# Neighbourhood attention: the order of ScalarE's work in the dilated stage, and how many taps of a 5x5 convolution TensorE takes

**Profiler page.** One profiled execution on the slowest core, in us unless ns is written; L12 is line 12 of the kernel. 1 busy time (PEld: TensorE's weight loads), 2 busy tenths in 40 slices (PEclk: granted clock), 3 DMA queues, 4 the chain that ended last, 5 costly groups with the idle time before them and its releaser, 6 DMA issues. The chain is left out here.

```text
span 1608.3 us, 17310 instructions; the slowest of 8 cores (1565.9 to 1608.3 us)
## 1 busy us (share of the span) xinstructions
PE 1263.1 (79%) x5014; PEld 569.8 (35%) x5014; DVE 1294.6 (80%) x1467; ACT 855.7 (53%) x2284; POOL 1027.8 (64%) x700
## 2 busy tenths in 40 slices
PE   6999999997867778767776776777677767689877
PEld 3466444443323233223332322233222323233442
DVE  8567444354889999999999999999999999946557
ACT  0677433363355646565564555556555564445556
POOL 4122322101099999999999999999999999900000
PEclk9999955588978998999898889989989898999987
DMA  6300000000153333333332432443343344110000
GB/s 166 70 17 2 2 2 2 1 1 31 25 170 110 98 110 104 110 114 94 115 112 96 114 112 97 100 118 106 107 113 98 112 92 114 58 30 0 0 1 30
DMA packets 63500, 118.73 MB, mean 74 GB/s; under 512 B 4010, under 2 KB 61674, under 8 KB 62782
## 3 DMA queue, kind: packets, MB, share of 16 engines
q1 hardware_dynamic: 63406, 117.63, 25.9%
HBM read 110.66 MB, written 2.81 MB: 71 GB/s over the span
## 5 line engine op out<-in xcount | busy, mean ns | idle before, releaser
L1063 PE MATMUL PS<-Bb,WP 128*128 128x448 f32 x1344 | 642.5, 628 | 277.2 <-POOL Bb L1151 230.5
L1142 POOL TENSOR_TENSOR Bb<-DU,BR 128x896 f32<-128x896 f32 x336 | 693.6, 2094 | 1.5 <-DMA BR<-bc_rows 1.4
L1063 PEld LDWEIGHTS PS<-Bb,WP 128*128 128x128 f32 x1344 | 277.1, 217 | 639.7 <-POOL Bb L1151 281.6
L1188 DVE TENSOR_TENSOR_SCAN PS<-PS,Bb 128x898 f32<-128x898 f32 x231 | 466.5, 2020 | 4.9 <-ACT PS L1115 4.9
L1115 ACT ACTIVATE PS<-DL,Aneg 128x449 f32<-128x449 f32 x672 | 399.4, 625 | 0.0
L1194 DVE TENSOR_TENSOR Bb<-PS,CR 128x896 f32<-128x896 f32 x231 | 251.5, 1089 | 18.8
L1151 POOL TENSOR_TENSOR Bb<-Bb,CR 128x896 f32<-128x896 f32 x105 | 202.8, 1931 | 41.5 <-ACT hc L1091 30.3
L1188 DVE TENSOR_TENSOR_SCAN Bb<-PS,Bb 128x898 f32<-128x898 f32 x105 | 211.8, 2017 | 0.1
L1091 ACT ACTIVATE hc<-PS 128x2 f32<-128x2 f32 x198 | 33.8, 170 | 295.1 <-DVE Bb L1194 294.7
L1097 ACT ACTIVATE Bb<-hc 128x2 f32<-128x2 f32 x336 | 67.0, 199 | 66.0 <-DVE Bb L1194 58.0
L470 POOL COPY RB_again<-rinv_again 100x96 f32<-100x96 f32 x36 | 9.5, 264 | 111.3 <-DVE rinv_again L643 111.3
(11 more groups left out here) (274 smaller groups left out, 1749.6 us busy)
## 6 DMA issues: line engine op xcount, KB each, us to landing
BR<-bc_rows SPq DMA_DIRECT2D x112, 448.0 KB, 4.8
CR<-bc_rows SPq DMA_DIRECT2D x112, 448.0 KB, 4.0
VR_turned<-Vp SPq DMA_DIRECT2D x6, 544.5 KB, 9.0
M<-in_masks_dram SPq DMA_DIRECT2D x1, 1715.0 KB, 16.9
WP<-in_packed_dram SPq DMA_DIRECT2D x1, 1562.0 KB, 17.8
VR_turned<-in_x_dram SPq DMA_DIRECT2D x1, 1176.0 KB, 10.7
xg_save<-XG SPq DMA_DIRECT2D x1, 1176.0 KB, 6.3
XG_again<-xg_save SPq DMA_DIRECT2D x1, 1176.0 KB, 7.2
```

Source lines behind the costliest of these rows:

```text
L1063: ins = pe.matmul(PS[0:128, Y_BANKS[k], 0:SW], w("ident"), Bb[n % N_BB][:, j, 1:], start=(first and j == 0), stop=(g == NGN - 1 and j == G ...
L1142: pool.tensor_tensor(Bb[n % N_BB][:, :, 1:], DU[:, slot:slot + 1, :].broadcast_to([128, GN, SW]), BR[:, j % N_ROWS, :, :], ALU.mult).then_ ...
L1188: dve.tensor_tensor_scan(b if on_pool(n) else a, a, b, 0.0, ALU.mult, ALU.add).then_inc(scanned, 1)
```

**Starting point.**

| | us |
|---|---|
| time, median of 3 runs | 1618.12 (1609.63 to 1626.87) |
| time of the profiled execution | 1610.32 |
| span of its slowest core (core 3), granted clock 0.878 | 1608.3 |
| span of core 7, granted clock 0.873 | 1602.6 |
| spans of the six other cores, granted clock 0.908 to 0.913 | 1565.9 to 1574.3 |
| TensorE busy, of core 3's span | 1263.1 (79%) |
| VectorE busy | 1294.6 (80%) |
| ScalarE busy | 855.7 (53%) |
| GpSimd busy | 1027.8 (64%) |

**Computes.**

```python
def _na(q, k, v, kern, dil):                  # neighbourhood attention
    ih, iw = _na_idx(Hh, kern, dil), _na_idx(Ww, kern, dil)
    kn = k[:, :, ih, :, :][:, :, :, :, iw, :]
    attn = einsum('bnhwc,bnhxwyc->bnhwxy', q, kn)
    a = softmax(attn over x, y)
    vn = v[:, :, ih, :, :][:, :, :, :, iw, :]
    return einsum('bnhwxy,bnhxwyc->bnhwc', a, vn)

lepe = _dw(qkv[:, 2 * c:], lepe_w, lepe_b, 2) # depthwise 5x5: 25 taps a channel
v = _na(q, k, v, 7, 1)                        # first stage
v = _na(q, k, v, 9, 6)                        # dilated stage
res = v as (b, c, h, w) + lepe
x = x + _conv1x1(res, op_w, op_b)             # 96 channels, 56 x 56
```

**Patch.** Three things change. In the dilated stage ScalarE's exponentials of tile n are issued ahead of its copies for tiles n-1 and n-2, as in the first stage. TensorE takes 15 taps in place of 18, in five rounds a row block, so that each tile has one round where every fifth had two. VectorE takes 5 taps a row block in each stage, in place of 4 and 3.

```diff
 POS_PE = (5, 6, 7, 8)
-LEPE_FIRST, LEPE_SECOND, LEPE_ROUNDS = 4, 3, 6
+LEPE_FIRST, LEPE_SECOND, LEPE_ROUNDS = 5, 5, 5
 LEPE_PE = LEPE_FIRST + LEPE_SECOND
...
                     for n in range(T + 2):
-                        if which == 2 and 1 <= n <= T:
-                            keep(n - 1)
-                        if which == 2 and n >= 2:
-                            keep_r(n - 2)
                         if n < T:
                             exponentials(n)
-                        if which == 1 and 1 <= n <= T:
+                        if 1 <= n <= T:
                             keep(n - 1)
-                        if which == 1 and n >= 2:
+                        if n >= 2:
                             keep_r(n - 2)
```

**After the run.** Change in run time: +1.1%.

The changed kernel takes 1611.34 us (median of 20 runs, 1607.11 to 1630.61); the kernel before, timed beside it, 1612.26 us (20 runs, 1582.59 to 1636.19). The medians are 0.9 us apart. The ratio of the two is 1.0108 with a 95% interval of 1.0055 to 1.0161. It stands above one although the medians agree because the comparison leaves out every run more than 1.5% above its kernel's shortest one, and before had one unusually short run of 1582.59 us, so that only that run and 1604.96 were left on its side. By the medians nothing moved; what the changed kernel lacks is the rare run of 1583 us.

A forecast was written before the change was run, and what follows sets the result against it. The slowest core was taken to set the time, bound by TensorE's own work at half clock in the dilated stage: 1618.1 - 11.8 (rounds) + 1 (first-stage taps) = 1607; forecast 1605 us, range 1562 to 1617.

The forecast's parts named there:

- At half clock a tile is TensorE's own work: Dilated stage, slowest core: TensorE busy 139.4 of 140 us; tiles take 4.18 us with one round of small matmuls, 5.86 with two.
- Seven rounds fewer: Dilated stage, TensorE: 35 rounds of small matmuls instead of 42, 1.68 us each, save 11.8 us, all on the path.
- The extra taps: First stage, VectorE: 7 more taps about fit its idle time, costing at most 0.2 us each, 1 us in all.
- Exponentials first matter only at full clock: Dilated stage, ScalarE: exponentials ahead of copies save about 0.8 us a tile, up to 15 us, on fast cores only.
- Three chances in ten that no core falls: Dilated stage: if no core falls to half clock, the slowest comes to 1560 us; chance three in ten.
- The strongest way to no gain: Denser tiles bring longer 1.2 GHz, or in first stage too, about 1 us lost over each of 28 tiles; 1625 us.

**Why the prediction was wrong.**

**Main cause.** In the dilated stage all eight cores now run at TensorE's lower clock, where two of eight did in the profile before. Putting the exponentials first lets TensorE come earlier, and VectorE's join end later, at the round of taps that needs the joined PSUM banks; so TensorE stands idle for 0.81 us there, once a row block, where its matmuls had no gap before. In the profile the granted clock goes from 1.00 to 0.50 behind the first or the second such wait on every core, and stays there to the end of the stage. Five meaningless matmuls put into that wait brought the kernel to 1579.71 us, 2.3% under the kernel before (ratio 0.9771, 0.9694 to 0.9848); with the wait split by PSUM bank and no matmul added, 25 of 32 cores kept the higher clock. As the change stands, the seven rounds saved on a half-clock core are nearly all given back in the slowest of eight cores that are all slow: 1611.34 us against 1612.26.

Below, a core "falls" when it spends a good part of the dilated stage at 1.2 GHz, which shows as a span above 1588 us. Point by point:

- *At half clock a tile is TensorE's own work, 4.18 us with one round and 5.86 with two.* Right. Tiles after the change take 4.19 us, and five of them 20.9 where they took 22.6.
- *Seven rounds fewer are 7 x 1.68 = 11.8 us on the slowest core.* Right in kind, too large in size. The median span of a core that falls went from 1609.4 to 1601.5 us, 7.9 less. On core 7, slow in both profiles, the stretch from the first tile's output to the last is 144.35 us before and 136.69 after, 7.7 less: the clock fell at 190 us and not after 195, so more tiles ran at 4.19 us, and the first seven steps from output to output took 24.0 us where they had taken 23.7; the 28 others gained 7.9. Core 7 also came into the stage 2.2 us later (first output at 180.4, not 178.2), 1.0 us of that already there at the first tile of the first stage.
- *The extra taps cost at most 1 us in the first stage.* Right; they cost nothing. Its 28 tiles took 90.18 us on core 7 before and 90.12 after.
- *Exponentials first matter only at full clock, about 0.8 us a tile and up to 15 us in all, for cores that are not the slowest.* This is the step that failed, in its price and above all in its reach. The price: with the order alone changed, the first 25 steps from tile to tile at full clock took 73.9 us where they had taken 79.3, so 0.2 us a tile and not 0.8 (which over 36 tiles would be 29 us, not 15). The reach: TensorE now comes to the join before VectorE is done with it, and stands idle for 0.81 us, where only its weight load had waited, for 0.17 us. With the order alone changed, 61 of 80 cores fell, against 81 of 200 before; with the taps alone moved, 39 of 80. So a change that "only matters at full clock" decided whether there was a full clock.
- *Three chances in ten that no core falls, and a slowest core of 1560 then.* The clock was treated as luck, unrelated to the edit. It was not: in 20 runs of the kernel after no core escaped. The price of an escape was 10 to 25 us too low: in three of the four runs with five matmuls put into the wait no core fell, and they took 1569.73 to 1585.31 us.
- *The strongest way to no gain: denser tiles bring a longer stretch at 1.2 GHz, or in the first stage too.* The longer stretch came, but from an idle stretch, not from density: the runs with more matmuls in the wait or right behind it are those that kept the clock or got it back. In the first stage the clock stayed at 0.99 or 1.00 from 90 to 170 us on every core.

What also fell short is how eight cores make one time. Before, 3 cores of 8 fell in a run, on average; after, all of them. The slowest of eight fallen cores lies further above their median than the slowest of three: the slowest span of a run has a median of 1609.6 us after, 8.1 above the 1601.5 of a fallen core, and 1612.5 before, 3.1 above 1609.4. So of the 7.9 us that a fallen core gained, 5 went here. (The spans of before are those of 25 later runs of it, whose median time is 1614.39 us.)

What stays open is why cores fell before the change, 81 of 200 of them, with no such wait at the join. Cores 3 and 7 of the kernel before fell less than 1 us behind this, the only wait of TensorE's matmuls that the timeline shows between 186 and 200 us (core 3; on core 7 it is 0.25 us, before 194.66):

```profile
197.28 0.87 PE L507 MATMUL PS<-mask,identb 100*100 100x100 bf16 x3 [0.24 <-ACT Pr_again L590]
```

Core 0 has the same 0.25 us, before 195.08, and kept its clock, so a short wait may be what starts the fall there too, but that is not shown. Open as well is why some cores fall at the entry to the dilated stage. The granted clock over 170 to 180 us is under 0.90 on four or more cores of every trace; most are back at 1.00 by 180 us, some are not. With the wait after the join shortened and no matmul added, that entry is what set the time of the profiled execution, with one core in eight at 1604 us and seven at 1558.7 to 1575.9. No run changed the entry.

**What to carry to other kernels.**

When a core's time has two levels, ask first what the edit does to TensorE's idle stretches, and only then what it does to its work: taking a wait from one place can uncover another one that costs the clock. Look for one wait on a semaphore that covers several buffers, and split it by buffer: with the round waiting for each PSUM bank by itself, 25 of 32 cores kept 2.4 GHz, at no cost in work, though the kernel's time in those four runs still had a median of 1605.93 us, set in two of them by a single core. And where the metric is the slowest core, count the cores at each level over all runs; the medians of 1611 and 1612 us hid that the share of slow cores had gone from 81 of 200 to 160 of 160.

**What the runs showed of the hardware.**

The lower clock outlives its cause. On core 1 of the changed kernel TensorE is busy for 89.1 of 90 us from 180 to 270 us, its matmuls wait for no other engine from 192 to 312 us, and it is granted 0.50 over all that time, 120 us. The Trainium skill, "TensorE: Matmul & The Clock Gate", Part 1, puts the higher clock down to a TensorE that is busy; these rows show one that is busy by the profile and doesn't get it back with the stage's matmuls of 32 to 100 rows, so here the measurement decides. With five bf16 matmuls over 128x128 added two tiles behind the wait (1.81 us at the lower clock), core 0 was back at 1.00 some 4 us after they began.

In that run the cores go up and down several times in one stage. The Trainium skill, "TensorE: Matmul & The Clock Gate", in its section "A second HAM failure mode: psum-queue depth-cycling", tells of frequent short idle times between groups of matmuls that make the clock swing between its two levels. The trace agrees, with 0.81 us idle once a row block, before the fall that is shown.

One wait does not always suffice: on core 0 of the changed kernel the clock outlived the first join's 0.81 us and fell after the second, and with the order alone changed core 1 kept it through five such waits and fell behind the sixth, at 264 us. That the same stretch of code ends at either level, on cores that run the same instructions, is why one profile of such a kernel says little of the next run.
